# Last attention layer: the weights of the weighing are read from a bank of PSUM

### Which function is being tuned?

```python
xl = (x @ W).reshape(n, H, C)                      # H, C = 8, 32
a_src = jnp.einsum('nhc,hc->nh', xl, att_src)
a_dst = jnp.einsum('nhc,hc->nh', xl, att_dst)
...
logits = jax.nn.leaky_relu(a_src[src] + a_dst[dst], NEG_SLOPE)
seg_max = jax.ops.segment_max(logits, dst, num_segments=n)
ex = jnp.exp(logits - seg_max[dst])
denom = jax.ops.segment_sum(ex, dst, num_segments=n)
alpha = ex / denom[dst]
msgs = xl[src] * alpha[:, :, None]
out = jax.ops.segment_sum(msgs, dst, num_segments=n).reshape(n, H * C) + bias
```

### What was edited?

In the last attention layer ScalarE writes the exponentials twice: into `values` as before, where the matmul sums them, and into a new tile in PSUM, `ps_weight` (128 x 16 x 8, float32). The weighing waits for the second and reads its weights from there. The tile takes one bank, so that the sums take turns over three banks in the pattern of the first attention layer, and the waits of TensorE for freed banks follow from that pattern.

```diff
@@ -1200,10 +1200,10 @@
     sum_w = sums.shape[2]
     SG = SB // G
     RING = 2 * SG
-    BANKS = 3 if dots else 4
+    BANKS = 3
     IDLE_TURNS = 14
-    BANK = ((0, 1, 2, 0), (1, 2, 0, 1)) if dots else ((0, 1, 2, 3), (0, 1, 2, 3))
-    BACK = ((2, 2, 5, 3), (3, 3, 3, 3)) if dots else ((4, 4, 4, 4), (4, 4, 4, 4))
+    BANK = ((0, 1, 2, 0), (1, 2, 0, 1))
+    BACK = ((2, 2, 5, 3), (3, 3, 3, 3))
 
     def sem(what):
         return new_semaphore(f"{name}_{what}")
@@ -1245,6 +1245,7 @@
         factor = sb("factor", [P, H])
         if not dots:
             ps_ends = tmp.enter_context(nc.psum_tensor(f"{name}_ps_ends", [P, 512], F32))
+            ps_weight = tmp.enter_context(nc.psum_tensor(f"{name}_ps_weight", [P, SG, G, H], F32))
         ps_rows = tmp.enter_context(nc.psum_tensor(f"{name}_ps_rows", [P, 2, G, D if dots else P], F32))
         ps_scan = tmp.enter_context(nc.psum_tensor(f"{name}_ps_scan", [P, 512], F32))
         ps_sums = tmp.enter_context(nc.psum_tensor(f"{name}_ps_sums", [P, BANKS, 512], F32))
@@ -1374,9 +1375,12 @@
                         act.wait_ge(s_less, 2 * s + 2)
                         if old.n:
                             act.wait_ge(s_sums, SB * s)
-                        nc.scalar.activation(values[:, :, :, D:D + H],
-                                             scores[:, old.v, :, :].rearrange("p (q j) h -> p q j h", q=SG), ACT.Exp,
-                                             scale=scale).then_inc(s_weight, 1)
+                        by_group = scores[:, old.v, :, :].rearrange("p (q j) h -> p q j h", q=SG)
+                        weight = values[:, :, :, D:D + H]
+                        ins = nc.scalar.activation(weight, by_group, ACT.Exp, scale=scale)
+                        if not dots:
+                            ins = nc.scalar.activation(ps_weight[:, :, :, :], by_group, ACT.Exp, scale=scale)
+                        ins.then_inc(s_weight, 1)
                         lanes(old, 2)
                     if new:
                         if after:
@@ -1581,10 +1585,11 @@
                     nc.vector.tensor_tensor(to, to, ps_sums[:, BANK[q % 2][j], 0:sum_w], ALU.add).then_inc(s_added, 1)
 
                 def weigh(block, q):
+                    weight = values[:, q, :, D:D + H] if dots else ps_weight[:, q, :, :]
                     nc.vector.tensor_tensor(
                         values[:, q, :, 0:D].rearrange("p j (h c) -> p j h c", h=H),
                         gathered[:, block.c + q, :, 0:D].rearrange("p j (h c) -> p j h c", h=H),
-                        values[:, q, :, D:D + H].unsqueeze(3).to_broadcast([P, G, H, C]),
+                        weight.unsqueeze(3).to_broadcast([P, G, H, C]),
                         ALU.mult).then_inc(s_values, 1)
 
                 held = [None]
```

### What does the profiler show before the change?

One profiled execution on the slowest core, in us unless ns is written; L12 is line 12 of the kernel. 1 busy time (PEld: TensorE's weight loads), 2 busy tenths in 40 slices (PEclk: granted clock), 3 DMA queues, 4 the chain that ended last, 5 costly groups with the idle time before them and its releaser, 6 DMA issues. The chain is left out here.

```text
span 4014.0 us, 62542 instructions
## 1 busy us (share of the span) xinstructions
PE 2966.1 (74%) x11557; PEld 1931.9 (48%) x11603; DVE 2994.7 (75%) x6089; ACT 2093.2 (52%) x4688; POOL 2167.7 (54%) x2219
## 2 busy tenths in 40 slices
PE   4788855555674777777654776773489999999698
PEld 3677733333443565556433444442234444444456
DVE  8999855555544999899785777778668888888445
ACT  3699833333312565566215666662237777777321
POOL 2777577777665666666106777771015555555100
PEclk9899977777787999899886778776699999999899
DMA  4003033333315666666314444442246666665400
GB/s 139 7 15 45 19 99 102 103 105 103 66 55 173 192 193 198 192 190 194 73 42 122 123 122 121 121 120 25 89 128 174 175 179 173 175 179 169 134 0 32
DMA packets 286136, 468.36 MB, mean 117 GB/s; under 512 B 103065, under 2 KB 191487, under 8 KB 285929
## 3 DMA queue, kind: packets, MB, share of 16 engines
q0 software_dynamic: 127360, 355.00, 31.5%
q1 hardware_dynamic: 153605, 101.78, 9.6%
q10 hardware_dynamic: 5102, 10.84, 0.7%
HBM read 425.87 MB, written 41.87 MB: 117 GB/s over the span
## 5 line engine op out<-in xcount | busy, mean ns | idle before, releaser
L2064 POOL DMA_INDIRECT x_nodes<-dst_table,m_idx x440 | 416.5, 947 | 587.1 <-ACT m_idx L2072 296.5
L1310 POOL DMA_INDIRECT l_gathered<-xl_table,l_idx x448 | 465.4, 1039 | 339.8 <-ACT l_idx L1322 191.7
L1310 POOL DMA_INDIRECT l_gathered<-value_key_table,l_idx x448 | 451.1, 1007 | 243.0 <-issue 130.5
L1784 PE MATMUL l_ps_sums<-l_values,l_is_lane 128*128 128x257 f32 x880 | 322.2, 529 | 252.1 <-ACT l_values L1760 251.3
L1177 POOL DMA_INDIRECT l_gathered<-h_table,l_idx x440 | 417.3, 948 | 167.6 <-issue 114.2
L2166 PE MATMUL m_ps_sums<-x_nodes 128*128 128x512 f32 x880 | 466.7, 612 | 9.7 <-ACT x_nodes L2095 4.7
L1446 PE MATMUL l_ps_sums<-l_values,l_is_lane 128*128 128x272 f32 x896 | 348.2, 527 | 103.8 <-DVE sums L1581 48.7
L2153 PE MATMUL m_ps_hidden<-src_parts,m_lane_is 128*128 x880 | 417.3, 556 | 5.0 <-issue 3.6
L554 PE MATMUL ps_place<-place_chunks,place_lanes 128*128 128x440 f32 x1664 | 366.8, 377 | 70.2 <-ACT place_chunks L523 38.1
L1581 DVE TENSOR_TENSOR sums<-sums,l_ps_sums 128x264 f32 (+1 forms) x896 | 377.6, 421 | 48.6 <-PE l_ps_sums L1446 16.4
L1446 PE MATMUL l_ps_sums<-x_nodes 128*128 128x264 f32 x896 | 294.2, 446 | 148.3 <-ACT x_nodes L1333 74.2
(11 more groups left out here) (337 smaller groups left out, 6079.4 us busy)
## 6 DMA issues: line engine op xcount, KB each, us to landing
l_lane_row<-lane_rows_a SPq DMA_DIRECT2D x224, 128.0 KB, 3.5
m_lane_row<-lane_rows SPq DMA_DIRECT2D x88, 160.0 KB, 3.9
l_gathered<-value_key_table,l_idx POOLq DMA_INDIRECT x448, 3.9
l_gathered<-xl_table,l_idx POOLq DMA_INDIRECT x448
l_gathered<-h_table,l_idx POOLq DMA_INDIRECT x440, 2.7
x_nodes<-dst_table,m_idx POOLq DMA_INDIRECT x440, 4.0
value_key_table<-p_slots SPq DMA_DIRECT2D x26, 256.0 KB, 2.0
x_nodes<-x_table SPq DMA_DIRECT2D x2, 3328.0 KB, 12.6
```

What stands on the lines that cost most here:

```text
L1310: pool.indirect_dma_start(gathered[:, c, j, :], None, table, bass.IndirectOffsetOnAxis(idx[:, c, j:j + 1], 0))\
L1784: nc.tensor.matmul(ps_sums[:, G * u + j, 0:width], is_lane[:, u, j, :], values[:, u, j, :], start=True, stop=True).then_inc(s_sums, 1)
L2064: pool.indirect_dma_start(gathered[:, c, :], None, table, bass.IndirectOffsetOnAxis(idx[:, u, j:j + 1], 0))\
```

### How fast was the old version?

| | before |
|---|---|
| time, median of 3 runs | 4015.85 us (4011.61 to 4017.92) |
| the profiled execution: its time, its span | 4016.03 us, 4014.0 us |
| TensorE matmuls, busy share of the span | 74% |
| VectorE | 75% |
| ScalarE | 52% |
| GpSimd | 54% |
| mean granted clock of TensorE | 0.873 |

### What did the forecast say?

The prediction took GpSimd's issue of gathers to bound the last attention layer: a floor of 20.0 us a block, raised to about 20.7 by VectorE's close 19.8, saves 1.2 x 28 = 34 us, giving 3982 us, range 3968 to 4006.

### Did it help?

The kernel now needs 0.71% less time.

The changed kernel takes 3985.87 us (median; 3981.6 to 3986.87) against 4013.73 us for the kernel before (now the median of 4 runs): ratio 0.9929, 95% interval 0.9912 to 0.9946, or 28 us less. The profiled execution spans 3984.1 us against 4014.0.

A forecast was written before the change was run, and what follows sets the result against it.

The forecast's parts named there:

- GpSimd's gathers set the pace of the layer: Last attention layer: GpSimd's issue of 448 gathers was said to set this stage, at 21.9 us a block of 16.
- The main cause of the gain is the weighing's one operand: Last attention layer: weights in PSUM stop weighings withholding SBUF from gathers; mean gather falls from 1039 ns towards 950.
- 1.40 to 1.95 us for a held gather: Last attention layer: claimed time of a gather that starts while VectorE weighs, against 0.95 us undisturbed.
- The weighing keeps its duration: VectorE's weighing was to stay at 1.22 us with its weights in PSUM.
- 40 us of gathers: Last attention layer: most that shorter gathers could gain, 448 x 0.09 = 40 us.
- plus part of the 13 us that gathers wait for weighings: Last attention layer: further gain expected from the gathers' idle time before weighings, part of 13 us.
- About half a microsecond a block for three banks in place of four (14 us): VectorE's path: extra waiting between matmuls and additions with three banks, perhaps 0.5 us a block.
- 0.3 us a block for the second exponential (8 us): VectorE's path: the second exponential stands ahead of the weighing and adds about 0.3 us a block.
- 20.0 us a block for GpSimd: Last attention layer after the change: GpSimd's floor for 16 gathers of 1.25 us each.
- 19.8 for VectorE: VectorE's path a block after the change: 19.0 us without gather waits, plus second exponential and three banks.
- 0.7 us on the larger: Some gain lost because VectorE's 19.8 us comes close to GpSimd's floor of 20.0, giving about 20.7 us a block.
- 20.7 us a block: Last attention layer: forecast time of a block after the change, a saving of 1.2 x 28 = 34 us.

### Why was the prediction right?

I forecast 3982 us (3968 to 4006), and 3986 was measured. The mechanism of the gain was right and shown. What I took off again for costs had nearly the right size by luck: two of its terms didn't hold, and the real cause was one that I hadn't seen.

Here a gather is one indirect DMA of GpSimd, a weighing is VectorE's multiplication of gathered rows by their weights, and it frees their place in the ring of buffers.

- **GpSimd's gathers set the pace of the layer: right for the kernel before.** Its 448 gathers start within 612.6 us, with 0.30 us between most of them and little other idle time. When they became shorter by 40.1 us in sum (465.4 to 425.3), the layer became shorter by 27.1 us (612.6 to 585.5) and the kernel by 28 (ratio 0.9929, interval 0.9912 to 0.9946).
- **The main cause of the gain is the weighing's one operand: right, and shown.** A gather that starts while VectorE multiplies with both operands in SBUF is held until that instruction ends; with the weights in PSUM it isn't. With everything else of the change kept and the weighing reading SBUF again, the kernel took 4026.8 us, 1.003 of the kernel before, its longest gather 1938 ns; with the operand in PSUM the longest is 1122 ns and the time 3985.9 us. I had given 1.40 to 1.95 us for a held gather; in the whole layer before, the 94 gathers that start under a weighing take 0.94 to 2.00 us, median 1.48, as it depends on how much of the weighing is left, and those that start under an addition, with one operand in PSUM, at most 0.96. The Trainium skill's page "SBUF — State Buffer", section "Who interferes with whom", says that a VectorE instruction with two inputs in SBUF contends with a GpSimd instruction that reads SBUF. This kernel's gathers read their row numbers from SBUF, and the trace agrees: 0.94 or 0.95 us for all 90 gathers that start under a weighing once its weights lie in PSUM.
- **The weighing keeps its duration: right.** 1216 ns with an operand in PSUM, 1222 without.
- **40 us of gathers, "plus part of the 13 us that gathers wait for weighings": the second half was wrong.** These waits grew, from 13.4 to 29.4 us. A gather that comes earlier meets a ring that isn't free yet.
- **About half a microsecond a block for three banks in place of four (14 us): wrong.** The change with four banks took 0.9934 of the kernel before, with three 0.9929, and the layer 585.3 and 585.5 us, though TensorE's waits for additions fell from 51.8 to 11.3 us in a window of 500. Three banks alone on the kernel before took 1.0009 of its time (1.0 to 1.0019, so at most 8 us). I had taken VectorE's idle time ahead of additions as a price that grows with fewer banks; it was 25.2 us in the window before and 28.0 after, on seven per cent more additions.
- **0.3 us a block for the second exponential (8 us): mis-sized.** Behind the change VectorE idles 2.4 us ahead of 96 weighings, 0.1 us a block, as it scales a tile of sums meanwhile. With the exponential to PSUM taken first and VectorE waiting for that alone, the kernel took 0.9936, no gain.
- **What took the 13 us instead (40.1 less 27.1) is a loop of one block through both engines,** which I missed since I compared each engine's own sum (20.0 us a block for GpSimd, 19.8 for VectorE) and put 0.7 us on the larger because they came close, an allowance that I took from no row. The loop in one block of the profile after: weighing 1.17 us, start of the gather that it frees 0.94, eleven more gathers 13.75, landing and score 3.02, from there to the next weighing 1.99. These are that block's 20.87 us cut up, so the sum by itself proves nothing; it is longer than either engine's own sum. What shows that the loop binds is the run that cuts it: with the score of the next block's third group moved behind the first weighing, the gathers' waits fell from 29.4 to 9.7 us, the layer from 585.5 to 568.4 us between first and last gather (from 616.6 to 603.7 up to its last weighing), and the kernel to 0.99 of the kernel before (0.9884 to 0.9917).
- So my 20.7 us a block came close to the measured 20.9 by luck: two terms that don't hold in that size and an allowance without a row stood in for a loop that I hadn't seen.

What stays open: with the weighing on SBUF, three banks and the second exponential together cost 0.3% (1.0017 to 1.0043), or 11 us. Three banks alone cost 3 us by the times, and 7 us by the layer in its one profiled execution (619.6 against 612.6 us from first to last gather). The exponential explains little of the other 4 to 8 us by delaying the weighing, for VectorE idled only 2.3 us ahead of 91 weighings there, again 0.1 us a block. What makes up the rest isn't shown.

### What carries over to other kernels?

When GpSimd issues gathers beside VectorE, look at the spread of the gathers' durations, not only at the median (946 ns here in both kernels). The tail here began inside VectorE instructions with both operands in SBUF; it went away when one operand was read from PSUM, and the multiplication cost the same (1216 ns, 1222 before). When an engine gets faster and its waits grow, don't compare the engines' sums, but follow the ring of buffers once around (who frees, who fills, who reads ahead of freeing): the sum of that loop can be the next bound (20.9 us a block here, against 20.0 for GpSimd by itself), and a move of one instruction in program order may cut it.

### What did the runs show that I had not expected?

- Scans of VectorE with their operands in SBUF hold a gather too: the one that started at 2397.93 us under such a scan (2397.75, 0.48 us) took 1.05 us. Of the 15 gathers over 1.0 us that are left (1122 ns at most), 14 start under such a scan; none starts under a scan that reads an operand from PSUM.
- The end of a held gather follows the end of the weighing by a nearly constant time: 0.81 to 0.82 us for all 74 gathers over 1.0 us that start under a weighing in the kernel before. An undisturbed gather takes 0.95 us, so by estimate a held one stops about 0.13 us after its start and does the rest of its work when the weighing has ended.
- TensorE's waits for a bank changed more than fourfold here (51.8 to 11.3 us of 500) and left the time as it was (0.9929 and 0.9934 of the kernel before).
